# Row moments kept in the rows, epsilon on VectorE, and slots reordered in a graph-attention kernel

**Profile.** The page is one execution under the profiler, slowest core; times in us unless marked ns, Lnnn a source line. Parts: engine busy times, 40 slices in busy tenths (PEclk is TensorE's granted clock), DMA queues, the critical chain, the costliest instruction groups (busy, mean ns, idle before and its releaser), DMA issues. The chain is left out here.

```text
span 1449.8 us, 38157 instructions
## 1 busy us (share of the span) xinstructions
PE 1270.0 (88%) x10450; PEld 1183.1 (82%) x10450; DVE 1211.1 (84%) x4768; ACT 1014.4 (70%) x3638; POOL 865.7 (60%) x1040
## 2 busy tenths in 40 slices
PE   5898888617999999969999999999984499999998
PEld 4787877517999999967888888988873499999997
DVE  2899989749999999955789899899885499999997
ACT  3877777405666666638989899899881266666665
POOL 2378887775555555553447777677656455555554
PEclk9999999758999999978999999889995699999999
DMA  7811111111222222247000000000000122222221
GB/s 193 174 36 34 35 35 33 37 49 39 72 69 68 68 74 67 63 112 205 1 7 19 24 22 20 22 24 16 24 24 30 48 66 65 73 70 70 67 70 35
DMA packets 114126, 82.08 MB, mean 57 GB/s; under 512 B 22952, under 2 KB 105404, under 8 KB 113921
## 3 DMA queue, kind: packets, MB, share of 16 engines
q1 hardware_dynamic: 95808, 45.38, 13.2%
q0 software_dynamic: 18112, 34.27, 7.1%
HBM read 43.44 MB, written 39.66 MB: 57 GB/s over the span
## 5 line engine op out<-in xcount | busy, mean ns | idle before, releaser
L853 ACT ACTIVATE hh<-bank,wst 128x128 f32<-128x128 f32 x1240 | 354.8, 369 | 184.2 <-PE bank L701 184.2
L701 PE MATMUL bank<-xsT,wst 128*128 128x128 f32 x2480 | 331.1, 277 | 0.0
L713 PE MATMUL bank<-experts,hh 128*128 x2480 | 329.1, 276 | 1.1 <-ACT hh L853 1.1
L452 POOL DMA_INDIRECT rows_by_pair<-X,idx_rows x256 | 257.1, 1004 | 97.3 <-issue 90.2
L701 PEld LDWEIGHTS bank<-xsT,wst 128*128 128x128 f32 x2480 | 304.7, 194 | 0.0
L713 PEld LDWEIGHTS bank<-experts,hh 128*128 128x128 f32 x2480 | 303.4, 193 | 1.5 <-issue 1.5
L769 ACT ACTIVATE ps<-es,negm 128x128 f32<-128x128 f32 x640 | 251.0, 414 | 18.0 <-DVE es L943 17.7
L474 POOL DMA_INDIRECT out_dram<-yo,xs x155 | 160.6, 1036 | 147.6 <-issue 84.3
L474 POOL DMA_INDIRECT between_blocks<-yo,xs x155 | 162.2, 1047 | 137.4 <-DVE yo L1248 72.6
L600 PE MATMUL bank<-hsb,pT 128*128 128x32 f32 (+1 forms) x1280 | 183.9, 291 | 0.8 <-ACT pT L779 0.8
L600 PEld LDWEIGHTS bank<-hsb,pT 128*128 128x128 f32 x1280 | 173.3, 210 | 2.1 <-issue 1.0
(11 more groups left out here) (147 smaller groups left out, 2417.1 us busy)
## 6 DMA issues: line engine op xcount, KB each, us to landing
xs<-rows_by_pair SPq DMA_DIRECT2D x310, 66.5 KB
X<-in_x_dram SPq DMA_DIRECT2D x32, 256.0 KB, 4.1
X<-between_blocks SPq DMA_DIRECT2D x32, 256.0 KB, 3.8
experts<-in_L_ffn_W_dram SPq DMA_DIRECT2D x32, 128.0 KB, 2.6
rows_by_pair<-X,idx_rows POOLq DMA_INDIRECT x256, 2.4
between_blocks<-yo,xs POOLq DMA_INDIRECT x155
out_dram<-yo,xs POOLq DMA_INDIRECT x155
rows_by_pair<-no_row SPq DMA_DIRECT2D x1, 1862.0 KB, 17.3
```

The lines of the kernel that those rows point to most:

```text
L452: pool.indirect_dma_start(rows_dram, bass.IndirectOffsetOnAxis(ap=idx_rows[l][:, n:n + 1], axis=0), X[:, n, :], None).then_inc(scattered, 16)
L701: mm = pe.matmul(HH_[k][:, c * P:(c + 1) * P], wst[k][:, c // 2, (c % 2) * P:(c % 2 + 1) * P], xsT[k % 2][:, :], start=True, stop=True)
L713: mm = pe.matmul(y, hh[k % 2][:, 2 * e + c, :], w2_c.rearrange("p a d -> p (a d)"), start=(c == 0), stop=(c == 1))
L853: ins = act.activation(hh[k % 2][:, c, :], HH_[k][:, c * P:(c + 1) * P], func, bias=wst[k][:, c // 2, HID + c % 2:HID + c % 2 + 1])
```

**Starting point.**

| what | us |
|---|---|
| median of 3 runs (1445.3 to 1453.12) | 1446.24 |
| the profiled execution's own time | 1451.59 |
| its span in the profile | 1449.8 |
| PE busy in the span | 1270.0 |
| DVE busy | 1211.1 |
| ACT busy | 1014.4 |
| POOL busy | 865.7 |

**Computes.**

```python
x = x + gat0(layernorm(x), adj, W, a)          # 1 head, elu at the end
x = x + moe0(layernorm(x))                     # 8 experts, top 2, softmax of the two, ReLU, hidden 256
x = x + gat1(layernorm(x), adj, W, a)          # 4 heads of 32, elu at the end
x = x + moe1(layernorm(x))                     # 8 experts, softmax of all, then top 2, GELU, hidden 256

def layernorm(x, eps=1e-5):
    m = mean(x); v = var(x)
    return (x - m) / sqrt(v + eps)
```

**Modification.** The ring `mv` goes; VectorE writes both moments of a row into columns 128 and 129 of `X`. VectorE adds epsilon there in a new `add_eps`, GpSimd raises to the power in place, and the copy to `X` and its semaphore go. In both attentions VectorE's order is changed; in the second, TensorE's logits move from unit 2 to unit 3, ScalarE's gate exponential from unit 1 to unit 0, and elu's exponential ahead of the copy of the parts.

```diff
...
+        def moment(groups, lo, hi):
+            first, last = groups[0], groups[-1]
+            rows = X[:, QG * first:QG * last + QG, lo:hi].rearrange("p (q g) m -> p q g m", g=QG)
+            return rows[:, ::max(last - first, 1), :, :].rearrange("p q g m -> p q (g m)")
+        def of_step(l, t):
+            return [q for q in (t - 5 - l, t + 1) if 0 <= q < NQ]
         def graph(q, g, lo, hi):
...
-            def deviations(l, t, lo, hi):
+            def deviations(l, t):
                 n = l * MOMENTS + t + 2
-                var = mv[t % RQ][:, lo:hi, :, 1].rearrange("p n g -> p (n g)")
-                pool.wait_ge(moments, n)
-                pool.tensor_scalar(var, var, EPS, None, ALU.add).then_inc(eps_added, 1)
+                groups = of_step(l, t)
+                var = moment(groups, P + 1, P + 2)
                 pool.wait_ge(eps_added, n)
-                pool.tensor_tensor(var, var, neghalf[:, 0:(hi - lo) * QG], ALU.pow).then_inc(rstd, 1)
+                pool.tensor_tensor(var, var, neghalf[:, 0:len(groups), :], ALU.pow).then_inc(rstd, 1)
                 pool.wait_ge(rstd, n)
-            def scale_rows(q, m):
+            def scale_rows(q):
...
                 wait(pool, xT_done, n - 2)
-                pool.tensor_tensor(xn[q % 2][:, :, :], X[:, QG * q:QG * q + QG, 0:P], each(m[:, :, 1], P),
+                rows = X[:, QG * q:QG * q + QG, :]
+                pool.tensor_tensor(xn[q % 2][:, :, :], rows[:, :, 0:P], each(rows[:, :, P + 1], P),
                                    ALU.mult).then_inc(xn_ready, 1)
...
                 for t in range(-1, NQ + 8 + 2 * l):
-                    first, second = t + 1 < NQ, 0 <= t - 5 - l < NQ
-                    if l and second:
+                    if l and 0 <= t - 6 < NQ:
                         add_elu(t - 6)
...
                     if l and 0 <= t < NQ:
-                        scale_rows(t, mv[(t - 1) % RQ][:, 0, :, :])
-                    if first or second:
-                        deviations(l, t, 0 if first else 1, 2 if second else 1)
-                    if second:
-                        q = t - 5 - l
-                        pool.tensor_copy(X[:, QG * q:QG * q + QG, P:P + 2],
-                                         mv[t % RQ][:, 1, :, :]).then_inc(moments_kept, 1)
+                        scale_rows(t)
+                    if of_step(l, t):
+                        deviations(l, t)
                     b, part = divmod(t - 8 - 2 * l, BQ)
...
                         pool.wait_ge(slots_done, l * NR + b + 1)
-                        pool.wait_ge(moments_kept, l * NQ + BQ * b + part + 1)
                         for n in range(RG * b + QG * part, RG * b + QG * part + QG):
...
                                 turn_parts(t, j)
-                                logits(t)
                             else:
                                 scores(t, j, u)
+                                logits(t)
                             mix(t, j, u)
...
                             ins = act.activation(xn[t % 2][:, g, :], graph(t, g, 0, P), ACT.Identity,
-                                                 scale=mv[(t - 1) % RQ][:, 0, g, 1:2])
+                                                 scale=X[:, QG * t + g, P + 1:P + 2])
                         ins.then_inc(xn_ready, 1)
...
                                 copy_x2T(t)
+                                exp_logits(t)
                             elif u == 1:
                                 copy_xT(t, j)
-                                exp_logits(t)
                             elif u == 2:
+                                exp_less(*late[0:2])
                                 copy_partsT(t, j)
-                                exp_less(*late[0:2])
                             else:
...
-                    lo, hi = 0 if there(t, -1, NQ) else 1, 2 if there(t, 5 + l, NQ) else 1
-                    if lo == hi:
-                        return
+                    groups = of_step(l, t)
+                    if not groups:
+                        return
+                    n = l * MOMENTS + t + 2
                     dve.wait_ge(stats_done, 2 * l * NQ + min(t + 2, NQ) + min(max(t - 4 - l, 0), NQ))
-                    for i in range(lo, hi):
+                    for q in groups:
                         for g in range(QG):
-                            ins = dve.bn_aggr(mv[t % RQ][:, i, g, :], st[t % RQ][:, i, g, :])
+                            ins = dve.bn_aggr(graph(q, g, P, P + 2), st[t % RQ][:, 0 if q > t else 1, g, :])
                     ins.then_inc(moments, 1)
+                def add_eps(t):
+                    groups = of_step(l, t)
+                    if not groups:
+                        return
+                    n = l * MOMENTS + t + 2
+                    var = moment(groups, P + 1, P + 2)
+                    dve.wait_ge(moments, n)
+                    dve.tensor_scalar(var, var, EPS, None, ALU.add).then_inc(eps_added, 1)
...
                 def take_logits(t):
-                    if not there(t, 6 + l, NQ):
-                        return
-                    q = t - 6 - l
+                    if not there(t, 6 + 2 * l, NQ):
+                        return
+                    q = t - 6 - 2 * l
                     dve.wait_ge(logits_done, l * NQ + q + 1)
...
                                       G_[:, 480:480 + QG * NE].rearrange("p (g e) -> p g e", g=QG),
-                                      each(mv[(q + 5 + l) % RQ][:, 1, :, 1], NE), ALU.mult).then_inc(lg_done, 1)
+                                      each(X[:, QG * q:QG * q + QG, P + 1], NE), ALU.mult).then_inc(lg_done, 1)
...
-                    b, exists = batch(t, 7 + l + (1 if l and n else 0))
+                    b, exists = batch(t, 7 + 2 * l)
                     if not exists:
...
                         invert_sums(t, j)
+                        maxima(t, j, 0)
                         take_logits(t)
-                        maxima(t, j, 0)
+                        weigh(t, j)
                         first(t, 0)
-                        weigh(t, j)
+                        negated_leaky_max(t, j, 0)
+                        place(t, 0)
+                        row_stats(t, 1)
                         first(t, 1)
-                        negated_leaky_max(t, j, 0)
+                        place(t, 1)
+                        row_stats(t, 0)
                         first(t, 2)
-                        place(t, 0)
-                        row_stats(t, 0)
-                        first(t, 3)
-                        place(t, 1)
-                        row_stats(t, 1)
-                        first(t, 4)
                         weights(t, 0)
                         row_moments(t)
+                        first(t, 3)
+                        add_eps(t)
+                        first(t, 4)
                         first(t, 5)
...
                         for u in range(4):
+                            if u == 0:
+                                take_logits(t)
                             if u == 1:
...
                             if u == 0:
+                                first(t, 0)
+                            elif u == 1:
+                                first(t, 3)
+                                first(t, 4)
+                                weights(t, 0)
+                            elif u == 2:
+                                first(t, 7)
+                                place(t, 0)
+                            else:
+                                second(t, 2)
+                                place(t, 3)
+                            maxima(t, j, u)
+                            if u == 0:
                                 first(t, 1)
-                                first(t, 2)
                             elif u == 1:
+                                weigh(*late[0:2])
                                 first(t, 5)
-                                place(t, 0)
+                                weights(t, 1)
                             elif u == 2:
                                 second(t, 0)
-                                place(t, 3)
-                                weights(t, 0)
+                                place(t, 1)
+                                weights(t, 3)
                             else:
                                 second(t, 3)
-                                weights(t, 3)
-                            maxima(t, j, u)
-                            if u == 0:
-                                first(t, 3)
-                            elif u == 1:
-                                first(t, 6)
-                                place(t, 1)
-                                weigh(*late[0:2])
-                            elif u == 2:
-                                second(t, 1)
-                                weights(t, 1)
-                            else:
-                                second(t, 4)
                                 elu(*late[0:2])
```

(26 more changed lines are left out.)

**Outcome.** The kernel needs nearly the same time, 0.35% less.

The changed kernel takes 1445.64 us (median of 19 runs, 1440.52 to 1451.16), the kernel before 1452.47 us in the same session (19 runs, 1443.89 to 1457.67). The ratio is 0.9965 with a 95% interval of 0.9948 to 0.9981: faster by about 5 us by the ratio (the medians lie 6.8 us apart), where 20 were forecast. The profiled execution of the changed kernel took 1443.59 us, with a span of 1441.8 us (1449.8 before).

A forecast was written before the change was run, and what follows sets the result against it. The prediction took GpSimd to bound the first attention, with VectorE close behind, and ScalarE to lead the second. Gains of 12 and 8 us took 1446 to 1426 us, range 1408 to 1441.

The forecast's parts named there:

- First attention, 12 us: First attention: epsilon addition and copy leave GpSimd's step, about 0.85 of 8.06 us; VectorE's floor limits the gain to 12 us.
- the floor of 7.8 to 7.9 us: First attention: VectorE's least time a step, put from 7.5 us busy plus one more small operation and unavoidable gaps.
- Second attention, 8 us: Second attention: moved slots aim at VectorE's waits for elu's (9.0 us) and the gate's exponential (8.6 us); gain 8 us.
- the term: Second attention: the 8 us gain expected from slots moved against VectorE's waits for elu's and the gate's exponentials.
- The way to end on the other side: Both attentions: epsilon addition and reordering cost VectorE 0.3 us in some 70 steps; net loss about 10 us, 1456 us; slower 0.07.

The follow-up runs named there:

- both lines moved: Changed kernel, second attention: VectorE takes the logits behind unit 0's leaky slope, ScalarE the gate exponential ahead of the four exponentials; 1427.2 us, ratio 0.9834 to the kernel before.

**Why the prediction was wrong, and where it was right.**

**The main cause.** The change was to bring 20 us and brought 5, because in the second attention the moved slots put VectorE in front of a result that ScalarE makes too late. VectorE now sums the gate's exponentials right behind the leaky slope of unit 1 and ahead of that unit's maxima; ScalarE computes them in unit 0 behind four exponentials and two copies. VectorE waits 22.4 us for them between 740 and 1080 us (8.6 before), and ScalarE, which works on once VectorE's maxima are done, waits 27.4 us for these (18.8 before). With ScalarE's gate exponential moved ahead of the four exponentials, one instruction of its order and nothing else, the kernel took 1428.27 us, a ratio of 0.9844 (0.9797 to 0.9891) to the kernel before against 0.9965 for the change. That is 0.988 of the changed kernel's time (0.9844 / 0.9965), 17 us of 1446, from one instruction's place. How these 17 us come about is shown only in part (see what stays open).

**First attention, 12 us: right.** The prediction took the epsilon addition and the copy out of GpSimd's saturated step, and let VectorE catch up as the new bound at 7.8 to 7.9 us a step. (Its 8.06 us for GpSimd's old step was one of the shorter ones; most took 8.14 and 8.37 us in turn.) The last scatter started at 308.1 us for 318.6, 10.5 us earlier; steps take 7.5 and 8.3 us in turn, and GpSimd now waits for VectorE. With VectorE's old order there and the moments in the rows, steps took 7.2 and 8.2 us and the last scatter came at 303.6 us: the gain is GpSimd's, the reordering of that stage costs 4.5 us of it, and the floor of 7.8 to 7.9 us was that of the new order and not VectorE's least.

**Second attention, 8 us: the step that failed.** The prediction read two waits of VectorE that "the moved slots aim at", for elu's exponential (9.0 us) and for the gate's (8.6 us), and booked them as won. It didn't put the producer and the consumer of the gate exponential into the two new orders side by side. The producer moved up by a unit, but to the end of unit 0; the consumer moved up as well, from behind other operations in unit 2 to directly behind the leaky slope in unit 1. Elu's wait did fall, to 3.3 us, and the gate's more than doubled. The stage took 470.7 us for 465.5 from its first power to its last. With the new slots put alone into the kernel before, the same wait is 23.5 us and the ratio 1.0017 (0.9982 to 1.0052): they bring nothing even without the moments. The prediction also took ScalarE for the leader of this stage; from 740 to 1040 us TensorE was busy longer, 287.24 us for ScalarE's 275.65. And it counted 25 epsilon additions for VectorE where the stage has 39, one for each power (25 of them for two groups).

**What the term was worth.** With the gate exponential ahead, the stage takes 454.9 us, 10.6 less than before, and the kernel comes to 1428 us, inside the range given. This looks like the 8 us, but it is not the saving that the prediction described. Two steps at a granted clock of 1.00 then take 12.87 and 13.54 us, where the kernel before took 13.05 and 13.20: the waits won made no step shorter. The difference lies in the kernel before's five steps of 14.3 to 17.5 us, each in or right behind a fall of the clock and together 13 us longer than steady ones; with the gate exponential ahead there are none. That the size comes near 8 us is luck.

**The new wait for the logits.** VectorE's wait for TensorE's logits is as long as the gate's (22.4 us), and shortening it brought nothing that was measured. Taking the logits behind the leaky slope cut it to 16.1 us and left the ratio at 0.9972 (0.9937 to 1.0007); adding this to the moved gate exponential cut it from 10.3 to 4.1 us and left 0.9834 beside 0.9844. The two waits look the same in a list.

**The way to end on the other side.** The prediction feared 0.3 us a step from the epsilon addition in VectorE's queue, and its 8 us hold no price for it. The steady steps of the second attention did grow by 0.3 us, from 13.13 to 13.46 us on average. The new slots put alone into the kernel before bring 0.2 us of that (13.34). With the second attention's old order kept and the moments moved, steady steps took 13.47 us; this is from one profile of a long run, though at a granted clock of 1.00, and the ratio was 0.9966 (0.9925 to 1.0006), too wide to price the epsilon by the time. As far as these steps show, either part alone lengthens them and the two do not add up, so undoing the slots was no cure; taking the gate's wait away was.

**What stays open.** Only 6 of the 17 us lie in steady steps (0.26 us in each of 24). Most of the rest lies in steps of up to 18.03 us in or right behind which TensorE's granted clock fell (to 0.50 in the longest); with the gate exponential ahead the clock stayed at 1.00 from 740 to 1040 us, where it averaged 0.97 in the changed kernel and 0.92 in the one before. All ten runs of the two kernels with the gate exponential ahead lie between 1425.5 and 1433.1 us, those of the kernel before in that session between 1443.0 and 1463.9, so it isn't one lucky profile. Why the clock stayed up was not tested by itself. Nor is it settled why the first attention's old order, 4.5 us faster in its own stage, left the whole kernel at 0.9999 (0.9975 to 1.0023).

**What to carry to other kernels.**

When slots move in a software pipeline, write the new orders of producer and consumer next to each other and count what stands ahead of the producer since their last common event; a result moved "earlier" is later if its reader moved further. The length of a wait in a list is not its price: of two waits of 22.4 us, taking one away brought 17 us, and cutting 6 us off the other brought nothing measurable. So ask which engine waits for the instruction behind the wait, and test it by moving one instruction. Compare steps at the same clock before reading the time of a whole stage, since a few long steps can make up more than the change does (13 us here). Work taken off a saturated engine is worth only the distance to the next one, which a busy share by stage shows beforehand: here 10.5 us of the 25 that GpSimd alone would have given back (an estimate, 0.85 us in each of 29 steps).

**What the runs showed of the hardware.**

**A tiny operation of VectorE can take as long as GpSimd's large one.** In the kernel before, VectorE's `negm` (128x4) took 0.15 to 0.17 us as a rule, but 468 ns on average between 740 and 1080 us. This is VectorE's row, and below it GpSimd's addition of 128x512 at that moment, both from the kernel before:

```profile
881.87 1.70 DVE L934 SCALAR_TENSOR_TENSOR negm<-nmx 128x4 f32<-128x4 f32 x1
...
882.33 1.20 POOL L414 TENSOR_TENSOR X<-X,mn 128x512 f32<-128x512 f32 x1
```

It ends 0.04 us after GpSimd's does. In the changed kernel the mean of `negm` is 175 ns (17.0 us in all for 46.8 before), but `oh` (128x64), another small operation, has a mean of 870 ns for 213 before. The Trainium skill, "SBUF — State Buffer", section "Who interferes with whom", says that a VectorE instruction with two inputs in SBUF contends with a GpSimd instruction that reads SBUF. The same section of the Trainium skill calls the port pair that the two engines share an exclusive lock and says that issue order decides who blocks. Both operations have two such inputs, and the rows agree that VectorE's is held up; which was issued second they don't show, since by its start VectorE's row is the earlier one. That VectorE's maxima and leaky slopes, which have at most one input in SBUF, never took more than 0.69 us in that stretch of the kernel before fits too.

**TensorE's clock and the spread of the times.** Where the clock fell in the second attention of the changed kernel, a step took up to 18.03 us for 13.5. The kernel before spread over 21 us from run to run in one session (23 runs), the one with the gate exponential ahead over 5 us (4 runs) and the one with both lines moved over 5.5 us (6 runs). That the clock makes this spread was not tested.
